# One exponential for the first picture set, the last group's addition ahead of its columns, and other fillers on TensorE

**Profiler page.** How to read it: one execution, slowest core, us unless ns; L and a number is a source line. 1 busy time by engine, 2 the same in 40 slices (tenths; PEclk the granted TensorE clock), 3 DMA queues, 4 the chain that set the end, 5 groups by cost and what they waited for, 6 DMA issues and landing times.

```text
span 158.3 us, 3464 instructions
## 1 busy us (share of the span) xinstructions
PE 145.3 (92%) x1372; PEld 127.2 (80%) x1372; DVE 66.8 (42%) x205; ACT 61.2 (39%) x170; POOL 36.0 (23%) x54
## 2 busy tenths in 40 slices
PE   7899999999999976897999999999999999999950
PEld 4466767677788865786999999999999999999830
DVE  1036889999997566631231111010355101112160
ACT  0312357867876631115650524324032061520310
POOL 8215305855765763061000000000000000000000
PEclk9999999999999995569999999999999999999996
DMA  5999736012706993000160674929260000000022
GB/s 152 308 395 388 297 67 256 4 30 45 267 18 191 333 418 143 2 0 0 25 244 0 207 327 133 398 54 424 72 248 0 4 2 0 0 0 4 0 80 78
DMA packets 7200, 22.22 MB, mean 140 GB/s; under 512 B 1060, under 2 KB 4496, under 8 KB 5136
## 3 DMA queue, kind: packets, MB, share of 16 engines
q1 hardware_dynamic: 6096, 20.62, 36.1%
q10 hardware_dynamic: 1088, 1.38, 2.6%
HBM read 20.75 MB, written 0.62 MB: 135 GB/s over the span
## 4 chain that ended last, share of the span: by engine, by line
PE 80%; DVE 8%; DMA 4%; ACT 2%; issue 2%; ACTq 1%; DVEq 0%
PE psum L988 80%; DMA front<-fr_dram 4%; DVE hb L967 2%; ACT lex L473 1%; DVE xn L643 1%; ACT L582 1%; DVE h L613 1%; DVE pr L666 0%; DVE mx L659 0%; DVE stat L619 0%; ACTq L396 0%; DVE rstd L637 0%; DVE tokT L794 0%; DVE h L608 0%; DVE shared L786 0%
## 5 line engine op out<-in xcount | busy, mean ns | idle before, releaser
L582 ACT ACTIVATE km<-psum,b1s 128x160 f32<-128x160 f32 x64 | 24.9, 394 | 40.4 <-PE psum L988 34.9
L988 PE MATMUL psum<-tokT,w1s 128*128 128x160 f32 x256 | 38.0, 300 | 0.9 <-DVE tokT L794 0.7
L988 PEld LDWEIGHTS psum<-tokT,w1s 128*128 128x128 f32 x256 | 35.5, 190 | 1.4 <-issue 0.9
L988 PE MATMUL psum<-km,w2s 128*128 128x160 f32 x256 | 35.9, 299 | 0.0
L988 PEld LDWEIGHTS psum<-km,w2s 128*128 128x128 f32 x256 | 35.2, 190 | 0.2 <-issue 0.2
L954 DVE TENSOR_SCALAR xps<-psum,b2s 128x120 f32<-128x120 f32 x16 | 5.5, 344 | 50.5 <-PE psum L988 50.5
L988 PE MATMUL psum<-front,xps 128*114 128x256 f32 (+1 forms) x60 | 15.4, 384 | 0.0
L325 POOL TENSOR_TENSOR pr<-pr,wrec 128x608 f32<-128x608 f32 x8 | 9.7, 1208 | 8.5 <-DVE wrec L680 8.4
L988 PEld LDWEIGHTS psum<-front,xps 128*114 128x114 f32 (+1 forms) x60 | 9.1, 165 | 2.5 <-issue 0.7
L988 PE MATMUL psum<-shared,xn 114*128 114x240 f32 (+1 forms) x24 | 7.4, 479 | 0.5 <-DVE shared L786 0.5
L437 ACT ACTIVATE km<-psum,const 128x228 f32<-128x228 f32 (+1 forms) x20 | 7.2, 421 | 0.5 <-PE psum L988 0.5
(11 more groups left out here) (103 smaller groups left out, 184.1 us busy)
## 6 DMA issues: line engine op xcount, KB each, us to landing
w1s<-w_dram SPq DMA_DIRECT2D x8, 1024.0 KB, 6.9
w2s<-w_dram SPq DMA_DIRECT2D x8, 1024.0 KB, 4.9
xps<-xp_dram SPq DMA_DIRECT2D x3, 342.0 KB, 7.7
vz<-xv SPq DMA_DIRECT2D x32, 19.0 KB
front<-fr_dram ACTq DMA_DIRECT2D x3, 185.0 KB, 5.7
front<-fr_dram SPq DMA_DIRECT2D x3, 185.0 KB, 4.4
xps<-xp_dram SPq DMA_DIRECT2D x2, 228.0 KB, 9.0
out_dram<-hb SPq DMA_DIRECT2D x4, 114.0 KB
```

What stands on the lines that cost most here:

```text
L582: nc.scalar.activation(gT[:, e % 2, c, :], bank[F1_BANK[i % 4]][:, 0:SLOTS], ACT.Gelu, bias=b1s[:, e * NH + c:e * NH + c + 1]).then_inc(ge ...
L988: return nc.tensor.matmul(out_, lhsT, rhs, start=start, stop=stop, **kw)
```

**Timings so far.**

| what | before |
|---|---|
| time, median of 3 runs | 159.63 us (158.66 to 159.69) |
| the profiled execution: its time, its span | 160.34 us, 158.3 us |
| TensorE busy in the span | 145.3 us (92%) |
| VectorE busy | 66.8 us (42%) |
| ScalarE busy | 61.2 us (39%) |
| GpSimd busy | 36.0 us (23%) |
| share of TensorE in the chain that ended last | 80% |
| granted clock of TensorE, mean of the span | 0.958 |

**Reference program.**

```python
scores = softmax(einsum('bsd,ed->bse', x, router_w), axis=-1)      # 8 experts
scores_t = swapaxes(scores, 1, 2)
gate_vals, sel_idx = top_k(scores_t, capacity)                     # 10 of 38 rows per picture and expert
tokens = x[b_idx, sel_idx]
h = gelu(einsum('becd,edh->bech', tokens, w1) + b1[None, :, None, :], approximate=False)
y = einsum('bech,ehd->becd', h, w2) + b2[None, :, None, :]
out = zeros_like(x).at[b_idx, sel_idx].add(y * gate_vals[..., None])
```

**Modification.**

- The first set's four exponentials become one over all four groups (`first_exp`). The factors `rstd` are multiplied in on VectorE (`router_scale`), and the sums, which came with the exponentials, are a reduction on VectorE (`router_sum`).
- On VectorE the last group's addition (`add_rows(5, 1)`) and `row_stats(5, 1)` stand ahead of the first set's columns; `next_eight(0)` and `keep_two(0)` stand ahead of the last group's `newton_square` and `newton_apply`, and some of the two sets' small steps change places.
- On TensorE the last group's transposes stand between the fillers, ahead of the second of them and of `spread_router(0)`. The fillers were 2, 5 and 3; they are 1, 2, 9, 1 and 2, and the last two stand behind `slots_back(0)`.

```diff
@@ ScalarE
+            def first_exp():
+                a, b = SETS[0]
+                n = rows(a)
+                act.wait_ge(lsh_done[0], 2)
+                nc.scalar.activation(lex[0:n, a:b, :], lsh[0:n, a:b, :], ACT.Exp).then_inc(lex_done[0], 1)
...
             take_xnT(4, 1)
-            router_exp(0)
-            router_exp(1)
-            router_exp(2)
-            router_exp(3)
+            first_exp()
             take_xnT(5, 1)
@@ VectorE
+            def router_scale():
+                a, b = SETS[0]
+                n = rows(a)
+                dve.wait_ge(lsh_done[0], 1)
+                dve.wait_ge(rstd_done[1], b)
+                nc.vector.tensor_tensor(lsh[0:n, a:b, :], lsh[0:n, a:b, :],
+                                        rstd[0:n, a:b].unsqueeze(2).to_broadcast([n, b - a, E]),
+                                        ALU.mult).then_inc(lsh_done[0], 1)
+
+            def router_sum():
+                a, b = SETS[0]
+                n = rows(a)
+                dve.wait_ge(lex_done[0], 1)
+                nc.vector.tensor_reduce(rsum[0:n, a:b], lex[0:n, a:b, :], AX.X, ALU.add).then_inc(soft_done[0], 1)
...
             router_max(0)
             router_shift(0)
+            router_scale()
             newton_square(4, 1)
             newton_apply(4, 1)
+            add_rows(5, 1)
+            router_sum()
             router_reciprocal(0)
             router_divide(0)
+            row_stats(5, 1)
             router_columns(0)
-            add_rows(5, 1)
-            row_stats(5, 1)
             mean_var(5, 1)
             best_eight(0)
             without_best_eight(0)
+            next_eight(0)
+            keep_two(0)
             newton_square(5, 1)
             newton_apply(5, 1)
-            next_eight(0)
-            keep_two(0)
             without_best_ten(0)
             router_max(1)
+            picks(0)
             router_shift(1)
-            picks(0)
             count_picked(0)
+            slot_numbers(0)
             router_reciprocal(1)
-            slot_numbers(0)
             router_divide(1)
             router_columns(1)
             spread_slots(0)
@@ TensorE
             attention_out(5)
             route(4)
             pe.wait_ge(yt_done, PAIRS)
+            keep_warm(1, Y_BANK)
+            transpose_rows(5, 1)
             keep_warm(2, Y_BANK)
-            pe.wait_ge(h_done[1], 6)
-            transpose_rows(5, 1)
             spread_router(0)
             route(5)
-            keep_warm(5, Y_BANK)
+            keep_warm(9, Y_BANK)
             spread_router(1)
-            keep_warm(3, Y_BANK)
+            keep_warm(1, Y_BANK)
             slots_back(0)
+            keep_warm(2, Y_BANK)
             gather(0)
             gather(1)
             slots_back(1)
```

More of the change, by code:

```diff
@@ L700, in router_reciprocal @@
                 n = rows(a)
-                dve.wait_ge(lex_done[k], b - a)
+                if k == 0:
+                    dve.wait_ge(soft_done[0], 2)
+                else:
+                    dve.wait_ge(lex_done[1], b - a)
                 nc.vector.reciprocal(rrec[0:n, a:b], rsum[0:n, a:b]).then_inc(soft_done[k], 1)
@@ L706, in router_divide @@
                 n = rows(a)
-                dve.wait_ge(soft_done[k], 2)
+                dve.wait_ge(soft_done[k], 3 - k)
                 nc.vector.tensor_tensor(sc[0:n, a:b, :], lex[0:n, a:b, :],
```

**Effect.** Run time went down by 2.4%.

| what | before | after |
|---|---|---|
| time, median of 4 executions each, same chip | 159.56 us (158.66 to 159.69) | 155.55 us (155.24 to 155.74) |
| ratio, with its 95% interval | | 0.9759 (0.9719 to 0.9798) |
| the profiled execution: its time, its span | 160.34 us, 158.3 us | 155.74 us, 153.7 us |
| granted clock of TensorE, mean of the span | 0.958 | 0.992 |

A forecast was written before the change was run, and what follows sets the result against it. TensorE was taken to bound the kernel where the change acts, with the expert layers waiting for the gathers. Terms of 1.4 + 1.8 + 0.9, about 4 us saved, led to 155.8 us, range 154.8 to 158.3 us.

The forecast's parts named there:

- the early gap: TensorE's 1.10 us idle before the last group's transposes; the moved-up addition lets them fill it, so the clock stays full.
- The first two gathers: Ahead of the expert layers: at full clock they were to take 1.8 instead of 3.57 us.
- the last four: The remaining gathers ahead of the expert layers: at full clock 2.9 instead of 3.87 us.
- start 1.4 us earlier: Start of the gathers: shorter chain to the slot numbers and fewer fillers after it, about 1.4 us if clock is full.
- The chain to the slot numbers: Router's path to the slot numbers: columns 0.2 us later, spreading not waiting for transposes, a gain of only about 0.2 us.
- fewer fillers at full clock: Ahead of the slots' way back: one filler instead of three, which took 0.55 us each at half clock.
- The sum, about 4 us: Whole path to the expert layers: 1.4 us earlier gathers plus 1.8 and 0.9 us shorter gathers.
- The strongest way to the other side: Clock falls anyway; half-clock fillers delay second spreading 0.9 us, gathers 0.7 us; about 160.3 us; no separate chance given.

**Why the prediction was right.**

The prediction of 155.8 us for a measured 155.55 us was right, and so was its main reason, that the clock stays full with the early gap filled and nine fillers for five. That just these fillers would be enough was expected without a row that shows it; kernels with a part of the change held the clock in 1 to 7 of 10 executions, so this step had some luck. The main cause of the gain is that TensorE's granted clock no longer falls to half ahead of the gathers. In the profiled execution of before it fell at about 59.5 us, some two microseconds after TensorE had idled 1.10 us, and was 0.50 (1.2 GHz) from 60 to 69 us, with another 1.46 and 0.50 us of idle time in between; in the one of after it was 1.00 (2.4 GHz) throughout that stretch. What the clock alone is worth, the kernel before shows by itself: in 44 executions of the same program the median was 156.28 us where the span's mean clock was 0.99 or more (6 executions) and 159.58 us where it was under 0.96 (10 executions). The changed kernel had 0.99 or more in all 8 executions, at 155.24 to 155.74 us. So of some 3.2 us against the median of before (158.76 us), about 2.5 us are the clock's, held in every execution now, and about 0.7 us is left at equal clock. That rest needs both parts of the change: at 0.99 or more the new TensorE stream with the old order on VectorE and ScalarE took 156.35 us (7 executions), and the new order with the old numbers of fillers 156.19 us (a single one).

Which part holds the clock, the runs show by kernels that have one part alone. The table sets beside them TensorE's idle time from 56 to 64 us in each profiled execution (8 us less the busy time of the windows) and the share of executions with a mean clock of 0.99 or more.

| kernel | idle, 56 to 64 us | at 0.99 or more | median us |
|---|---|---|---|
| before | 2.85 | 6 of 44 | 158.76 |
| before, with six fillers for two in the early gap | 2.30 | 1 of 10 | 158.54 |
| before, with nine fillers for five | 2.30 | 3 of 10 | 157.22 |
| before, with the whole new TensorE stream | 1.56 | 7 of 10 | 156.42 |
| after, with the old numbers of fillers | 2.59 | 1 of 10 | 157.71 |
| after, with the four exponentials back | 1.06 | 8 of 10 | 155.82 |
| after | 0.98 | 8 of 8 | 155.55 |

Neither part is enough: the new TensorE stream alone gave 2.3 us, the new order on VectorE and ScalarE alone 1.05 us by the medians (156.19 to 159.69 us, so not clear of the spread), and only both together held the mean clock at 0.987 or more in every execution, 8 of the changed kernel and 10 with the four exponentials back. The step from each kernel's idle time to its clock is argued from seven kernels side by side, with the idle time of one execution each; why the same kernel falls in one execution and not in the next isn't settled by these runs. Nor does the mean clock explain every difference: with the four exponentials back, two executions at 0.987 and 0.988 took 155.59 and 155.69 us and three at 0.996 to 0.998 took 156.47 to 156.98 us, and with nine fillers alone 156.62 us came at 0.979 and 157.24 us at 0.992. What makes up this spread of about 1 us is open.

Point by point:

- The first two gathers were to take 1.8 us instead of 3.57 us and took 1.89 us; the last four were to take 2.9 us instead of 3.87 us and took 2.98 us. Both terms, half the old duration where the clock was 0.50, were right.
- The gathers were to start 1.4 us earlier and started 1.88 us earlier, 0.13 us of which the trace already had ahead of the change. The term was a little too small. The chain to the slot numbers gained 0.34 us (0.47 less the 0.13) and not 0.2: the first spreading, which no longer waits for the last transposes, starts 0.63 us earlier (56.89 us instead of 57.52 us) and the first search 0.57 us earlier, while VectorE's steps from that search to the slot numbers take 2.98 us instead of 2.88 us. From the slot numbers to the gathers 1.41 us fell away (1.56 us instead of 2.97 us), where fewer fillers at full clock were to save 1.2 us.
- The sum, about 4 us, was worked out from one execution of before in which the clock had fallen for about ten microseconds. At 160.34 us it was the slowest of this kernel on record. The sum holds against it (the spans differ by 4.6 us) and against the four executions timed beside it (4.0 us), but against the median of the 44 it is 3.2 us. The prediction took the fall as a fixed property of the kernel, which it isn't.
- The fall was put down to the early gap of 1.1 us, with the nine fillers named beside it and without a price for either. That was too narrow for a cause: with that gap alone filled the kernel took 158.54 us, and in its profiled execution the clock fell some 4.6 us later than before, behind the second gap (the wait ahead of the second set's spreading); with the gap left and the rest of the new TensorE stream in place the kernel took 156.42 us, with full clock in 7 of 10 executions. The second gap, of about 1.5 us, seems to have weighed more: nine fillers alone, which shorten it to 0.70 us, brought the kernel before to 157.22 us, 1.1 us under the executions of before timed beside it.
- The strongest way to the other side was that the clock falls all the same and the fillers at half clock cost 0.7 us, about 160.3 us in all. It didn't fall in any of the 8 executions.
- The single exponential, which gives the change its name, is worth 0.11 us on the chain from the router's maximum to the columns: with four exponentials put back the kernel took 155.82 us, against 155.55 us.

The Trainium skill, in "TensorE: Matmul & The Clock Gate", section "Part 1: The HAM clock gate", says that "the default state is throttled, and activity releases the throttle"; this case's trace agrees, with 0.50 after the idle stretches and 1.00 again from about 70 us, after TensorE had worked from 64 us on. Its section "A second HAM failure mode: psum-queue depth-cycling" tells of short idle stretches between groups of products, frequent enough that the clock swings, there as products cycle through PSUM banks. No run here shows that cause, but the traces agree on the short stretches: some of 1.10, 0.70 and 0.50 us, with TensorE waiting for VectorE, came ahead of a fall to 0.50 in the kernel with nine fillers alone.

**What to carry to other kernels.**

Where TensorE waits for a chain on another engine ahead of dense work, look at the granted clock of the dense work as well as at the wait: a few idle microseconds in all cost here another 2.5 us behind them. Fillers paid for that when, with the earlier transposes, they left only about 1 us of idle time ahead of the dense work and stood where TensorE would wait anyway. With the first gap alone filled the clock held in 1 of 10 executions, with the second alone shortened in 3 of 10. And before one execution's clock is made the base of a forecast, compare the mean clock of several: this kernel's time spread over 3.9 us by it.

**What the runs showed of the hardware that was not expected.**

The fall of the clock is not a fixed property of a program. In these runs the kernel before was granted a mean clock of 0.99 or more in 6 of 44 executions and under 0.96 in 10, with no change to program or inputs, and its executions lay around a few separate levels (about 0.995, 0.987, 0.977, 0.967 and 0.957). The fall also came where no single idle stretch was longer than 1.1 us: with nine fillers for five as the only change TensorE idled 1.10, 0.70 and 0.50 us between products, and the clock was 0.50 from 64 to 67 us.
